# Fix products of a graph layer: one PSUM bank and a later place in the slot, some masks built earlier, a shorter tail

### What does this kernel compute?

```python
# x (50000, 256), 12500 edges sorted by dst, 8 relations
hx = jnp.einsum('ni,rio->rno', x, weight)
msg = hx[edge_type, src]
agg = jax.ops.segment_sum(msg, dst, num_segments=num_nodes)
node_repr = agg * 0.5 ** 0.5 + h_bias
node_repr = node_repr + (x @ loop_weight) * 0.5 ** 0.5
out = _layernorm(x + node_repr, axis=-1)
```

### What does the change do?

Fix products use bank 5 alone, and main products five banks. TensorE issues a slot's fix product after the main product, not before it, and it waits until the product of the tile before has been added, since the bank is the same. VectorE's `add_rows` and ScalarE's `carry` of a tile move to the next slot, where `add_rows` comes right behind `low` and the reciprocals. 32 of the 99 masks are built in message slots and stored in `w_rel`, whose weights have been split by then. The tail is 7 tiles in place of 11, with a bank for each but the last; 3 tiles in place of 7 gather after the last block is stored, and GpSimd scatters a group before it gathers one for the last four groups.

```diff
--- before.py
+++ after.py
@@ -37,9 +37,10 @@
 BEFORE_SORT = 4
 MIXED = 72
 PAUSE = 6
-TAIL = 11
-LAST = 7
+TAIL = 7
+LAST = 3
 STORE_LATE = 6
+MADE_EARLY = 32
 CODE_LOW = 1 << 10
 CODE_SPAN = 25 << 10
 CODE_JUMP = (1 << 15) - CODE_SPAN
@@ -131,12 +132,12 @@
         elif q < LISTS_DONE:
             usable = range(5)
         else:
-            usable = range(6) if q < f_at[0] - 6 else range(4)
+            usable = range(6) if q < f_at[0] - 6 else range(5)
         b = min(usable, key=lambda k: last_use[k])
         bank.append(b)
         freed_by.append(last_use[b])
         last_use[b] = q
-    f_freed_by = [last_use[4], last_use[5]]
+    f_freed_by = last_use[5]
 
     WINDOWS = 10
     CHUNKS = FTP // WINDOWS
@@ -156,8 +157,9 @@
         return max(b + 1 for e, b in block_end.items() if e <= s)
 
     EARLY = (FT - LAST) // 4 * 4
-    EARLY_STEP = BROWS * (blocks_for(EARLY - 1) - blocks_for(AHEAD - 1)) // (EARLY - AHEAD)
-    EARLY_ROW = min(BROWS * blocks_for(i) - EARLY_STEP * i for i in range(EARLY))
+    STEPPED = EARLY - 4
+    EARLY_STEP = BROWS * (blocks_for(STEPPED - 1) - blocks_for(AHEAD - 1)) // (STEPPED - AHEAD)
+    EARLY_ROW = min(BROWS * blocks_for(i) - EARLY_STEP * i for i in range(STEPPED))
 
     message_rows = nc.dram_tensor("message_rows", (MROWS, D), F32).ap()
     rank_table = nc.dram_tensor("rank_table", (FTP, P), F16).ap()
@@ -440,13 +442,17 @@
             return y_ps[bank[q]][:, t * D:(t + 1) * D]
 
         def f_tile(i):
-            return y_ps[4 + i % 2][:, 0:D]
+            return y_ps[(5, 0, 1, 2, 3, 4, 5)[max(0, i - (FT - TAIL))]][:, 0:D]
+
+        def same_tile(i):
+            return w_rel[:, i * P:(i + 1) * P] if i < MADE_EARLY else same[:, i % WINDOW_RING, :]
 
         def at_slot(s):
             return slots[s] if 0 <= s < len(slots) else ("-", None, ())
 
         PART = R * KT * D // 8
         WINDOWS_AT = g_at[MPAIRS - 1] + 6
+        MASKS_AT = LISTS_AT + 16
 
         message_chunk = [buffer[:, :, :, :].rearrange("p b t d -> p (b t) d") for buffer in (x_in, y_out)]
         masks = [w_rel[:, b * WINDOWS * P:(b + 1) * WINDOWS * P].rearrange("p (j m) -> p j m", m=P) for b in range(2)]
@@ -541,6 +547,10 @@
                     sp.wait_ge(rank_table_out, 16)
                     for u in range(2):
                         load_ranks(u)
+                for u in range(MADE_EARLY // UNIT):
+                    if s == MASKS_AT + (u + 1) * UNIT:
+                        sp.wait_ge(same_built, (u + 1) * UNIT)
+                        load_ranks(u + 2)
                 if s - 7 in late_at:
                     store_late(late_at[s - 7])
                 if s + 4 in late_at:
@@ -554,7 +564,7 @@
                     if f + 6 < FT:
                         wait(sp, f_product, f - 1)
                         load_window(f + 6)
-                    if f % UNIT == UNIT - 1 and f // UNIT + 2 < UNITS:
+                    if f >= MADE_EARLY and f % UNIT == UNIT - 1 and f // UNIT + 2 < UNITS:
                         sp.wait_ge(same_built, f + 1)
                         load_ranks(f // UNIT + 2)
             for i in range(2):
@@ -595,6 +605,9 @@
             pool.wait_ge(bound_made, 1)
             nc.gpsimd.tensor_copy(early_bound[:, :], early_bound_i[:, :]).then_inc(bound_made, 1)
             pool.wait_ge(bound_made, 2)
+            nc.gpsimd.affine_select(out=early_bound[:, :], in_=early_bound[:, :], compare_op=ALU.is_gt, fill=float(BROWS * (BLOCKS - 3)), base=STEPPED,
+                                    pattern=[[0, 1]], channel_multiplier=-1).then_inc(bound_made, 1)
+            pool.wait_ge(bound_made, 3)
             nc.gpsimd.affine_select(out=early_bound[:, :], in_=early_bound[:, :], compare_op=ALU.is_gt, fill=float(SKIP), base=EARLY,
                                     pattern=[[0, 1]], channel_multiplier=-1).then_inc(bound_made, 1)
 
@@ -622,7 +635,7 @@
                         held[i] = n
 
             def gather_fix(i):
-                blocks = blocks_for(i) if i < EARLY else BLOCKS
+                blocks = blocks_for(i) if i < STEPPED else BLOCKS - 3 if i < EARLY else BLOCKS
                 rows = min(N, blocks * BROWS)
                 wait_stored(blocks)
                 nc.gpsimd.indirect_dma_start(y_fix[:, i % FIX_RING, :], None, out[0:rows, :],
@@ -656,14 +669,20 @@
                 pool.wait_ge(message_moved, j + 1)
                 scatter(j)
             assert early_fix == AHEAD
+            def gather_group(n):
+                for i in group_tiles(n):
+                    if i == 4 * n and n >= 4:
+                        pool.wait_ge(fix_scattered[(n - 4) % 4], fix_gathers(n - 4))
+                    gather_fix(i)
+
             for n in range(FGROUPS):
-                for i in group_tiles(n + 2):
-                    if i == 4 * (n + 2) and n >= 2:
-                        pool.wait_ge(fix_scattered[(n - 2) % 4], fix_gathers(n - 2))
-                    gather_fix(i)
+                if n < FGROUPS - 4:
+                    gather_group(n + 2)
                 for i in group_tiles(n):
                     pool.wait_ge(f_normed, i + 1)
                     scatter_fix(i)
+                if FGROUPS - 4 <= n < FGROUPS - 2:
+                    gather_group(n + 2)
             pool.wait_ge(flag_ready, 1)
             flag = pool.value_load(repair_flag[0:1, 0:1], min_val=0, max_val=1 << 20)
             for n in range(FGROUPS - 4, FGROUPS):
@@ -900,8 +919,9 @@
             def same_ranks(i):
                 if i % UNIT == 0:
                     dve.wait_ge(ranks_loaded[(i // UNIT) % 2], 16 * (i // UNIT // 2 + 1))
-                wait(dve, f_product, i - WINDOW_RING + 1)
-                nc.vector.tensor_scalar(same[:, i % WINDOW_RING, :], ranks[:, (i // UNIT) % 2, i % UNIT, :], row_rank[:, i:i + 1], None, ALU.is_equal).then_inc(same_built, 1)
+                if i >= MADE_EARLY:
+                    wait(dve, f_product, i - WINDOW_RING + 1)
+                nc.vector.tensor_scalar(same_tile(i), ranks[:, (i // UNIT) % 2, i % UNIT, :], row_rank[:, i:i + 1], None, ALU.is_equal).then_inc(same_built, 1)
 
             def add_rows(i):
                 dve.wait_ge(fix_gathered[(i // 4) % 4], fix_gathers(i // 4))
@@ -948,7 +968,7 @@
                     nc.vector.tensor_copy(rank_row[0:FTP, 0:1], key_rank[0:FTP, RUN:P]).then_inc(rank_rows_ready, 1)
                 if k == 1:
                     dve.wait_ge(keys_ready, 1)
-                    dve.wait_ge(bound_made, 3)
+                    dve.wait_ge(bound_made, 4)
                     link(nc.vector.tensor_tensor(key_eq[0:FTP, :], key_f[0:FTP, :], next_f[0:FTP, :], ALU.is_gt))
                     link(nc.vector.scalar_tensor_tensor(out=key_eq[0:FTP, :], in0=next_f[0:FTP, :], scalar=0.0, in1=key_eq[0:FTP, :],
                                                         op0=ALU.is_ge, op1=ALU.mult))
@@ -990,6 +1010,8 @@
                     reciprocals_held(late_at[s - 2])
                 if s - 3 in group_end:
                     fix_reciprocals(group_end[s - 3])
+                for f in fs_before:
+                    add_rows(f)
                 if kind_before == "m" and before >= HOLD:
                     take_stats(before)
                 if s - 3 in group_end:
@@ -1000,14 +1022,16 @@
                     fix_take_stats(f)
                 if s - 1 in group_end:
                     fix_aggregate(group_end[s - 1])
+                if s == MASKS_AT:
+                    dve.wait_ge(rel_split, 8)
+                if 0 <= s - MASKS_AT < MADE_EARLY:
+                    same_ranks(s - MASKS_AT)
                 for f in fs:
-                    add_rows(f)
-                if s == f_at[0] - 3:
-                    for i in range(3):
+                    if MADE_EARLY <= f + 3 < FT - TAIL + 3:
+                        same_ranks(f + 3)
+                if s == f_at[FT - TAIL]:
+                    for i in range(FT - TAIL + 3, FT):
                         same_ranks(i)
-                for f in fs:
-                    if f + 3 < FT:
-                        same_ranks(f + 3)
                 if s in late_at:
                     take_held_stats(late_at[s], 0)
                 if s - 1 in late_at:
@@ -1179,7 +1203,7 @@
                     deviation_held(late_at[s - 2])
                 if s - 2 in group_end:
                     fix_deviation(group_end[s - 2])
-                for f in fs:
+                for f in at_slot(s - 1)[2]:
                     carry(f)
                 if block_end.get(s - 2, -1) >= HELD:
                     norm(2 * block_end[s - 2])
@@ -1284,10 +1308,14 @@
                 pe.wait_ge(message_loaded[i % WINDOW_RING], 16 * (i // WINDOW_RING + 1))
                 pe.wait_ge(same_built, i + 1)
                 wait(pe, carried, i)
-                if i < 2:
-                    wait_freed(f_freed_by[i])
-                wait(pe, f_summed, i - 1)
```

(13 more changed lines are left out.)

### Where does the old version spend its time?

The page is one execution under the profiler, slowest core; times in us unless marked ns, Lnnn a source line. Parts: engine busy times, 40 slices in busy tenths (PEclk is TensorE's granted clock), DMA queues, the critical chain, the costliest instruction groups (busy, mean ns, idle before and its releaser), DMA issues. The chain is left out here.

```text
span 688.6 us, 15464 instructions
## 1 busy us (share of the span) xinstructions
PE 599.7 (87%) x4505; PEld 550.5 (80%) x4505; DVE 519.4 (75%) x1808; ACT 438.5 (64%) x1048; POOL 424.2 (62%) x426
## 2 busy tenths in 40 slices
PE   2998997989999999899999999999999999899440
PEld 1887997888999998899999888787888888787310
DVE  6897756667676666767568998998999989899650
ACT  2444434576777676576666777777777787787640
POOL 1007877777777777777470275666676766666573
PEclk9999998999999999999999999999999999999755
DMA  7447575898798987988678899999999999997621
GB/s 259 150 127 230 199 237 183 294 324 290 267 322 297 312 290 263 296 298 260 225 243 279 269 270 300 296 296 316 314 311 329 318 294 326 324 300 245 196 94 40
DMA packets 70368, 180.42 MB, mean 262 GB/s; under 512 B 12990, under 2 KB 28800, under 8 KB 70287
## 3 DMA queue, kind: packets, MB, share of 16 engines
q1 hardware_dynamic: 50159, 131.75, 58.6%
q0 software_dynamic: 19584, 47.23, 21.0%
q10 hardware_dynamic: 544, 0.44, 0.2%
HBM read 102.23 MB, written 83.47 MB: 270 GB/s over the span
## 5 line engine op out<-in xcount | busy, mean ns | idle before, releaser
L855 DVE TENSOR_TENSOR xt_low<-xt_ps,xt_high 128x512 fp32r<-128x512 f32 x229 | 157.2, 687 | 120.2 <-ACT xt_high L1082 115.8
L1265 PE MATMUL y_ps<-w_low,xt_high 128*128 128x256 f32 x704 | 229.4, 326 | 0.0
L1265 PE MATMUL y_ps<-w_high,xt_high 128*128 128x256 f32 x704 | 199.6, 283 | 0.0
L1265 PE MATMUL y_ps<-w_high,xt_low 128*128 128x256 f32 x704 | 199.1, 283 | 0.0
L1082 ACT ACTIVATE xt_high<-xt_ps 128x512 fp32r<-128x512 f32 x229 | 137.2, 600 | 76.9 <-PE xt_ps L1232 76.7
L1113 ACT ACTIVATE y_out<-y_ps,rstd 128x256 f32<-128x256 f32 x352 | 146.9, 471 | 56.5 <-DVE rstd L893 56.4
L604 POOL DMA_INDIRECT gathered<-in_x,src_at x105 | 114.0, 1086 | 81.1 <-issue 79.0
L633 POOL DMA_INDIRECT out_rows<-y_fix,fix_at x99 | 99.0, 1000 | 96.4 <-ACT y_fix L1147 76.2
L1265 PEld LDWEIGHTS y_ps<-w_low,xt_high 128*128 128x128 f32 x704 | 134.6, 191 | 5.4
L1232 PE MATMUL xt_ps<-ident,x_in 128*128 128x128 f32 (+1 forms) x784 | 119.9, 276 | 20.8 <-DMA x_in<-in_x 6.1
L1265 PEld LDWEIGHTS y_ps<-w_high,xt_low 128*128 128x128 f32 x704 | 134.6, 191 | 3.3
(11 more groups left out here) (171 smaller groups left out, 792.5 us busy)
## 6 DMA issues: line engine op xcount, KB each, us to landing
x_in<-in_x SPq DMA_DIRECT2D x97, 512.0 KB, 5.0
out_rows<-y_out SPq DMA_DIRECT2D x97, 512.0 KB, 5.6
message_in<-message_rows SPq DMA_DIRECT2D x99, 128.0 KB, 5.4
block_space<-out_rows SPq DMA_DIRECT2D x10, 512.0 KB, 6.6
out_rows<-block_space SPq DMA_DIRECT2D x10, 512.0 KB, 4.3
ranks<-rank_table SPq DMA_DIRECT2D x12, 256.0 KB
w_rel<-in_L_gnn_weight SPq DMA_DIRECT2D x1, 2048.0 KB, 13.3
gathered<-in_x,src_at POOLq DMA_INDIRECT x105, 4.4
```

The source lines that it names most:

```text
L855: nc.vector.tensor_tensor(xt_low[:, q % XT_RING, :], xt_ps[q % 2][:, :], xt_high[:, q % XT_RING, :].bitcast(F32), ALU.subtract).then_inc(l ...
L1265: return nc.tensor.matmul(to, xt[:, at_row:at_row + P], w, start=start, stop=stop)
```

### What were the times without the change?

| | |
|---|---|
| time, median of 3 (range) | 691.85 us (690.63 to 693.29) |
| time of the profiled execution | 690.3 us |
| its span, granted clock | 688.6 us, 0.965 |
| busy: PE, PEld | 599.7 us (87%), 550.5 us (80%) |
| busy: DVE, ACT, POOL | 519.4 (75%), 438.5 (64%), 424.2 us (62%) |
| DMA | 180.42 MB, mean 262 GB/s |

### Faster or slower?

The edit cost 3.5% of the run time.

The changed kernel takes 716.04 us (median; 714.52 to 717.15) against 691.28 us for the kernel before: a ratio of 1.0352, interval 1.0324 to 1.038, so 24.8 us slower. The profiled execution has a span of 712.7 us against 688.6 us, 24.1 us more, at the same mean granted clock of 0.965.

The account below looks back on a forecast made before the run. VectorE and TensorE together limit the fix slots before; after, a closed ring across TensorE, ScalarE and VectorE does. 692 + 26 (fix slots) - 6 (tail) = 712 us, range 692 to 728, chance of slower 0.78.

Parts of the forecast that it names:

- The ring's length: Fix slots: turn, copy, low part, reciprocal, addition, fix until next turn and handing over follow in a closed chain, about 2.97 us.
- The mean slot: Fix slots after the change: 3.08 us on average, as full VectorE or a held-up ScalarE copy lengthens some.
- 2.81 for before: Fix slots before the change: 334 TensorE products in 50 us at about 18.8 a slot, 2.81 us each.
- 26 us of loss: Fix slots: 0.27 us more in each of some 96 slots, 26 us slower.
- The other side of the forecast: Fix slots: ScalarE and VectorE run early enough to keep the ring slack, giving 680 us; chance of faster 0.17.
- The tail: After the last main product: four tiles fewer follow and GpSimd sets the end; 6 us gained.
- 678 against 674 us: Kernel's end by GpSimd's transfers: 649.9 + 28.5 = 678 before, 655.9 + 13 + 5 = 674 after.
- transfers that move ahead: Tail: some GpSimd transfers run earlier, the reason given for counting 6 us gained.
- 655.9 us: Tail: when the last transfers begin after the change, some 6 us later than the 649.9 of before.
- the wait for the last sums: Tail: a wait of about 5 us that, with only 10 transfers, follows the last block after the change.
- The freed bank: Fix slots: the change takes away TensorE's wait for a main bank, 19.2 us in 240 us.
- some 6 us from bank and masks: Fix slots with a slack ring: freed bank and masks (about 0.3 us of VectorE in a third of slots) gain some 6 us.

### Why was the prediction right, and where it was off?

**The cause.** The change is 24.8 us slower (716.04 against 691.28 us) because it closes a ring across three engines in every fix slot. With one PSUM bank, a fix product waits until VectorE has added the tile before. That addition was put behind VectorE's low part, which needs ScalarE's copy, which needs TensorE's turn, and the turn stands behind the fix product of the slot before. With two fix banks in turn, four main banks and no such wait the kernel took 701.75 us; with only the wait put back, on banks that were free, 717.69: 2.42% for one wait, 16.7 us by the ratios (15.9 us between the medians, 16.5 us in the 96 fix slots of the traces). Cut at other places, with the single bank kept, the ring lets the time fall as well: to 696.81 us with addition and carry ahead of the low part and the copy, to 696.21 us with the fix product issued behind the next turn, which also puts it into the slot of its own addition. The Trainium skill states in "PSUM — Partial Sum Buffer", section "Engine vs sequencer instructions", that TensorE's products start and complete in program order; the trace agrees, as the turn at 528.65 us begins only 0.51 us behind the fix product at 528.14, which had waited 1.50 us.

**The ring's length, forecast as 2.97 us, was right.** In the trace of the changed kernel one full turn of it takes 3.00 us, from the fix product at 528.14 to that at 531.14 us, with at most 0.14 us between the end of one step and the start of the next. The close fit owes something to luck: from fix product to turn it took 0.51 us and not 0.43, and the addition began 0.08 us before the end of the low part, which nearly cancels.

**The mean slot, forecast as 3.08 us, was 3.11.** In the 96 slots up to the last main product the changed kernel takes 298.6 us, 3.11 us a slot, and the kernel before 267.1 us, 2.78. The forecast had 2.81 for before, from counted products, and so 26 us of loss; in these slots it was 31.5. That term was 5.5 us too small, about half of it by the slot of before, taken 0.03 us too long, and half by that of the changed kernel, taken 0.03 us too short. Since the changed kernel reached these slots 2.5 us earlier, 29.0 us were lost up to the last main product.

**The other side of the forecast, 680 us once the ring is slack, is not what the runs gave.** That the ring sets the pace was right, but the forecast gave the later places in the queues no price of their own. With the ring open (two fix banks, no wait for the tile just before) the kernel is still 1.67% slower than before, and with banks and order both as before 0.26% faster, within the noise. So once the ring is open the order costs 13.3 us. Part of what is left is in the trace of the first of these: TensorE waits 14.4 us for the carry, which stands behind ScalarE's copy as the addition stands behind the low part, and 8.3 us for main banks, in 400 to 640 us. How the 13.3 us divide between the places of the fix product, the addition and the carry was not separated. Moving the carry ahead of the copy, with two fix and four main banks, did not help: 708.36 us, as the waits for main banks rose from 8.3 to 32.5 us.

**The tail, forecast as 6 us gained, gave 4.9.** From the last main product to the last scatter it fell from 36.3 to 31.4 us. The forecast's own count, 678 against 674 us, gave 4 to 4.5; rounding that up to 6 for "transfers that move ahead" had no row behind it. The first gather behind the last block came 15.4 us after the last main product, where the forecast's 655.9 us put it at 14.9, and the wait for the last sums was 4.5 us, not 5.

**The freed bank did what was named, but could not pay.** The wait for a main bank, 19.2 us between 400 and 640 us before, is gone from the trace. Against the same kernel with four main banks, two fix banks and the wait in place, the changed kernel with its fifth main bank is 0.57% faster, 3.9 us and uncertain by some 2. Its 96 fix slots are no shorter, 298.6 against 298.0 us: while a ring of 3 us sets the pace, a main product that may start earlier only moves the waiting to the fix product, which waits 32.5 us in 400 to 640 us with five banks and 29.4 with four. Where the 3.9 us come from is open. The Trainium skill advises in "Perfetto Trace Analysis", section "Matmuls", that independent groups of products rotate through different PSUM banks so that the emptying of one overlaps the products of the next. The runs agree for the main products by these 3.9 us at most.

**The masks.** The forecast counted up to some 6 us from bank and masks in the case of an open ring, and that case put the time at 680 us. With the tail, the GpSimd order and the masks alone the kernel took 688.58 us, and its 96 slots 268.3 us against 267.1. No gain of the masks is visible there. Whether they paid for the four tiles that moved in from the tail was not separated. No variant that was run came near 680 us.

In all the forecast moved the time by 20 us, from 692 to 712, and it moved by 24.8. In the traces it is 24.1 us: 29.0 lost up to the last main product where 26 were forecast, and 4.9 gained in the tail where 6 were.

### What carries over to other kernels?

Before two uses of a buffer are folded into one, write down what the wait for it now needs on each engine, in the order of each queue, and follow that back; if it returns to the instruction that waits, the sum of the durations and hand-overs is a floor under every round, however idle the engines are. Here 2.97 us was worked out from five rows of the old trace, and 3.00 was measured. Such a ring can be cut at more than one link, and with no buffer added: moving the fix product behind the next turn on TensorE's queue took 2.75% off the ratio, and moving the addition and carry to the head of their queues 2.5%.

That a ring sets the pace does not say what is won by opening it: behind it the order of the queues was the next limit. With the ring open that order cost 13.3 us, nearly as much as the 16.7 us of the wait that closes the ring, and only runs with and without the wait, and one with the order undone, told them apart.

### What was not expected of the hardware?

The fix slots lost 12% in pace (3.11 against 2.78 us a slot) with almost no change of clock, though TensorE's busy time fell from 45.5 to 42.3 us in the 50 from 430 us on. The mean granted clock of the execution is 0.965 in both kernels. In steps of 20 us from 380 to 640 us it is 1.00 (2.4 GHz) everywhere before, and in the changed kernel everywhere but from 460 to 480 us:

```profile
460.00:480.00 20.00, 16.86 (x114) 15.48 (x113) 15.19 (x60) 12.23 (x33) 13.60 (x14) 0.91 0.79 256
...
475.00:480.00 5.00, 5.00 (x29) 4.70 (x28) 3.59 (x18) 2.40 (x7) 3.78 (x5) 0.67 0.73 198
```

In the last 5 us of these it is 0.67, so a part of them ran at the lower level, 1.2 GHz. The drop came right after the fix product at 474.26 us had waited 2.31 us; one turn there took 0.91 us in place of 0.60. That is far too little for 31.5 us.

DMA followed the pace: from a share of 0.96 at 301 GB/s to 0.82 at 260 GB/s in 430 to 480 us, with 8 block loads of `x` issued in place of 9. So the transfers were asked for more slowly, and did not set the pace.
